# Moving the mask's row-by-column sum from VectorE to ScalarE, and a normalised image into the padded buffer, in a four-layer image kernel

### What is the reference?

```
def _get_mask(x, mask_weight, filt):
    mu_x, mu_y = _get_mu(x)                      # centre of mass of every channel, rounded
    m = |posX - mu_x| + |posY - mu_y|            # a row term plus a column term
    m = 1.0 - m * mask_weight
    m = maximum(m, -1.0)
    return where(filt == 1.0, m, 1.0)

_L0: conv3x3(maximum(x * mask(x), 0)) + bias
_L1, _L3: 2x upsample by a 12-tap filter, + bias, leaky relu, clip to +-256, 2x downsample
_L2: in-projection (1x1) to x and z; f1, f2, f3 at 28x28, 14x14, 7x7;
     four state-space branches: softplus, exp(delta * A), a scan over the pixels, layer norm; 
     their sum * silu(z), out-projection (1x1)

x = x + _L0(_gn(x));  x = x + _L1(_gn(x));  x = x + _L2(_gn(x));  x = x + _L3(_gn(x))
```

### What was edited?

Four edits, and new tables for SP, PE, ACT and DVE:

1. `mm` moves from DVE to ACT. In place of one DVE instruction over 28 x 28 pixels it is 28 ACT instructions of 28 pixels, one for each row, with the row's distance as bias. `mx` waits for them by a new semaphore.
2. `B_GN` normalises into the inside of `pad` in place of `g2`, and `in_proj` reads it there by rows. It waits for the convolution of the same sample; the next sample's convolution input waits for `f1` and `z`. The waits of the last filter's normalisation for `f1` and `z` go.
3. The convolution's weights get a semaphore of their own and come as two DMAs behind the seven small early loads; the first `conv` waits for it.
4. The tables are written anew.

```diff
-                                                  g2[:, c, half * HALF:(half + 1) * HALF], start=(c == 0), stop=(c == 1))
+                                                  pad[:, c, 1 + half * (HH // 2):1 + (half + 1) * (HH // 2), 1:WW + 1], start=(c == 0), stop=(c == 1))
...
-                            act.wait_ge(conv_sum, 4 * s)
+                            act.wait_ge(slot_full, max(full("f1", s - 1), full("z", s - 1)))
...
                     elif k == B_GN:
-
-                        act.wait_ge(turned, 4 * chunk_pass(FIRST, s, 1) + 4)
+                        act.wait_ge(conv_sum, 4 * (s + 1))
...
-                        if k == LAST_GN or s in (1, 2):
-
-                            n = min(s + 2, N_SAMPLES - 1) if k == LAST_GN else s - 1
-                            act.wait_ge(slot_full, max(full("f1", n), full("z", n)))
...
+                for c in range(NC):
+                    sp.dma_start(conv_w[:, c, :, :], t["conv_w"][:, c, :, :]).then_inc(s_conv, 16)
...
+                    if s == 0 and g == 0 and n == 0:
+                        pe.wait_ge(s_conv, 16 * NC)
...
+                def mm(s, c):
+
+                    act.wait_ge(mask_vec, 18 * s + 16 + c)
+                    for h in range(HH):
+                        ins = nc.scalar.activation(msk[:, h * WW:(h + 1) * WW], dist[:, 1, c, :], ACT.Identity, bias=dist[:, 0, c, h:h + 1])
+                    ins.then_inc(mask_rows, 1)
...
-                def mm(s, c):
-                    dve.wait_ge(mask_vec, 20 * s + 16 + 2 * c)
-                    nc.vector.tensor_tensor(img(msk[:, :]), dist[:, 0, c, :].unsqueeze(2).broadcast_to([P, HH, WW]),
-                                            dist[:, 1, c, :].unsqueeze(1).broadcast_to([P, HH, WW]), ALU.add).then_inc(mask_vec, 1)
...
                 def mx(s, c):
-                    dve.wait_ge(mask_vec, 20 * s + 17 + 2 * c)
+                    dve.wait_ge(mask_rows, 2 * s + c + 1)
```

Of the tables, the mask's line of ACT and of DVE as they were and are:

```diff
-lk.0.1.1@3 lk.0.1.2@3 gn.0.1@0 sb.1@1 lk.0.1.3@3 lk.0.1.4@3 da.0@1 lk.0.1.5@3 lk.0.1.6@3 ev.3@2 lc.3@2 dist@0
+lk.0.1.7@3 lc.3@2 dist@0 lk.0.1.8@3 mm.0@0 lv.3@2 relu.0@0 mm.1@0 ve.2@1 relu.1@0 sa.2@1 sb.2@1 da.1.0@1 da.1.1@1
```

More of the change, by code:

```diff
@@ L81 @@
 SP_ORDER = """
[L82 to L85, removed]
+cl.6@2 bl.8@2 spill@1 load@0 cl.8@2 cl.7@2 bl.9@2 bcw.0@1 bcw.1@1 bcw.2@1 bl.0@1 cl.9@2 cl.0@1 dl.0.2@1 bl.1@1
@@ L86 @@
+xl.0.2@1 xl.1.3@1 dl.1.3@1 store@3 cl.1@1 bl.2@1 back@2 xl.2.0@1 bl.3@1 xl.2.1@1 dl.2.2@1 dl.2.1@1 xl.2.3@1 xl.2.2@1
+cl.2@1 dl.2.0@1 dl.2.3@1 bl.5@1 cl.3@1 bl.4@1 cl.5@1 cl.4@1 bl.6@1 bl.7@1 dl.3.1@1 xl.3.1@1 xl.3.2@1 xl.3.3@1 xl.3.0@1
+dl.3.0@1 dl.3.3@1 dl.3.2@1
 """
 PE_ORDER = """
[L89 to L90 removed]
@@ L91 @@
[L91 to L95, removed]
@@ new lines @@
+conv.2.0@0 var.0@1 red.2@1 conv.2.1@0 red.3@1 conv.2.2@0 conv.2.3@0 conv.2.4@0 conv.2.5@0 conv.3.0@0 conv.3.1@0
+conv.3.2@0 conv.3.3@0 conv.3.4@0 conv.3.5@0 cen.1@1 gm1.1@2 gm1.2@0 yi.2@1 red.4@1 gm2.2@0 red.5@1 var.1@1
+turn.1.0.0@0 turn.1.0.1@0 turn.1.0.2@0 turn.1.0.3@0 turn.1.1.0@0 up.1.0.0@0 up.1.0.1@0 v.3@1 up.1.0.2@0 up.1.0.3@0
+down.1.0.0@0 up.1.0.4@0 down.1.0.1@0 up.1.0.5@0 up.1.0.6@0 down.1.0.2@0 down.1.0.3@0 up.1.0.7@0 turn.1.1.1@0
+down.1.0.4@0 up.1.0.8@0 down.1.0.5@0 down.1.0.6@0 turn.1.1.2@0 turn.1.1.3@0 down.1.0.7@0 up.1.1.0@0 up.1.1.1@0
@@ L119 @@
+tc.1.0.2@0 tc.1.0.3@0 tc.1.1.0@0 lv.1@1
 """
@@ L136 @@
-sp1.3@1 sp2.3@1 clip.1.0.6@0 clip.1.0.7@0 sp3.3@1 clip.1.0.8@0 sp4.3@1 sc.7.0@1 sc.7.1@1
+clip.0.0.2@3 clip.0.0.3@3 db.8@2 clip.0.0.4@3 clip.0.0.5@3 sc.9.1@2 sc.10.0@2 sc.10.1@2 hc.9@2 hc.10@2 clip.0.0.6@3
+clip.0.0.7@3 mix.2.0@2 db.9@2 clip.0.0.8@3 sp1.0@1 sc.11.0@2 sp2.0@1 clip.0.1.0@3 sp3.0@1 fin.0.0.0@3 clip.0.1.1@3
+fin.0.0.1@3 sc.11.1@2 clip.0.1.2@3 sp4.0@1 hc.11@2 mr.0.0@0 clip.0.1.3@3 mr.1.0@0 mr.0.1@0 clip.0.1.4@3 mr.1.1@0 ms@0
+mc@0 clip.0.1.5@3 sp1.1@1 mb@0 sp2.1@1 clip.0.1.6@3 clip.0.1.7@3 sp3.1@1 sp4.1@1 db.0@1 clip.0.1.8@3 sc.0.0@1 hc.0@1
```

81 lines of the change are left out of this document (39 added, 42 removed).

### What does the profiler show before the change?

The page is one execution under the profiler, slowest core; times in us unless marked ns, Lnnn a source line. Parts: engine busy times, 40 slices in busy tenths (PEclk is TensorE's granted clock), DMA queues, the critical chain, the costliest instruction groups (busy, mean ns, idle before and its releaser), DMA issues.

```text
span 6168.2 us, 87368 instructions
## 1 busy us (share of the span) xinstructions
PE 5670.2 (92%) x32332; PEld 3724.0 (60%) x32332; DVE 5789.3 (94%) x4684; ACT 4072.5 (66%) x7971; POOL 127.8 (2%) x69
## 2 busy tenths in 40 slices
...
GB/s 55 104 95 94 110 88 96 111 92 98 113 90 96 110 98 92 112 83 102 112 86 100 107 83 108 107 86 106 102 89 109 107 87 105 101 88 111 109 78 52
DMA packets 332404, 597.08 MB, mean 97 GB/s; under 512 B 105206, under 2 KB 174014, under 8 KB 331850
## 3 DMA queue, kind: packets, MB, share of 16 engines
...
## 4 chain that ended last, share of the span: by engine, by line
DVE 43%; PE 18%; issue 17%; ACT 15%; SPq 4%; DMA 2%; DVEq 0%; ACTq 0%
DVE hb L1242 17%; DVE hb L1257 8%; PE ps L639 4%; DVE hb L1225 4%; PE ps L675 3%; DVE ys L1113 3%; PE ps L658 2%; SPq L510 2%; PE ps L619 2%; DVE hb L1220 2%; PE ps L751 2%; ACT xp L858 2%; ACT da L1012 2%; ACT da L1007 2%; SPq L494 2%
## 5 line engine op out<-in xcount | busy, mean ns | idle before, releaser
L1242 DVE TENSOR_TENSOR_SCAN hb<-da,hb 128x1570 f32<-128x1570 f32 (+2 forms) x704 | 2336.6, 3345 | 91.7 <-ACT da L1012 90.2
L604 PE MATMUL ps<-pad,conv_w 128*128 128x392 f32 x4608 | 1577.3, 495 | 0.0
L604 PEld LDWEIGHTS ps<-pad,conv_w 128*128 128x128 f32 x4608 | 862.9, 189 | 635.6 <-issue 24.1
L658 PEld LDWEIGHTS ps<-down_k,ys 121*128 121x128 f32 x9216 | 1108.5, 192 | 153.3 <-issue 65.6
L639 PE MATMUL ps<-xt,up_k 123*121 123x256 f32 (+2 forms) x4096 | 1132.2, 415 | 27.1 <-ACT ys L898 19.1
L1257 DVE TENSOR_TENSOR hb<-hb,c_t 128x3136 f32<-128x3136 f32 (+1 forms) x384 | 1150.3, 3009 | 3.4
L658 PE MATMUL ps<-down_k,ys 121*128 121x121 f32 (+1 forms) x9216 | 1135.2, 274 | 0.4 <-DVE xb L1177 0.3
L1012 ACT ACTIVATE da<-delta_t,a_neg 128x784 f32<-128x784 f32 x1024 | 908.2, 945 | 170.7 <-DVE hb L1242 168.8
L898 ACT ACTIVATE ys<-ps 121x512 f32<-121x512 f32 x1152 | 659.4, 591 | 406.5 <-PE ps L639 271.5
L1225 DVE TENSOR_TENSOR hb<-dx_t,b_t 128x3136 f32<-128x3136 f32 x256 | 869.6, 3419 | 1.4
L639 PEld LDWEIGHTS ps<-xt,up_k 123*121 123x121 f32 x4096 | 639.8, 184 | 307.5 <-ACT ys L898 109.9
(11 more groups left out here) (136 smaller groups left out, 5479.5 us busy)
## 6 DMA issues: line engine op xcount, KB each, us to landing
b_t<-scr SPq DMA_DIRECT2D x256, 392.0 KB, 4.7
dx_t<-vc SPq DMA_DIRECT2D x256, 392.0 KB, 6.6
delta_t<-vd SPq DMA_DIRECT2D x256, 392.0 KB, 6.9
c_t<-scr SPq DMA_DIRECT2D x256, 392.0 KB, 4.0
...
```

Of the source, the lines that this page charges most:

```text
L604: mm = nc.tensor.matmul(ps[:, half, 0:HALF], conv_w[:, c, tap, m * P:(m + 1) * P], pad[:, c, r0:r0 + HH // 2, tap % 3:tap % 3 + WW], start ...
L658: mm = nc.tensor.matmul(img(ps[:, reg, 0:17 * WW])[:, h + h0:h + h1, w + w0:w + w1], ys[0:KP, y % NY, at + n * P:at + (n + 1) * P], down_k ...
L1242: nc.vector.tensor_tensor_scan(h, a, b, 0.0, ALU.mult, ALU.add).then_inc(scan_done, 1)
```

### What were the times without the change?

| | us |
|---|---|
| median of 3 runs | 6166.72 (6165.22 to 6172.53) |
| the profiled execution | 6170.05 |
| its span | 6168.2 |
| DVE busy / PE busy / ACT busy | 5789.3 / 5670.2 / 4072.5 |
| one round in steady state | 184.87 |

### What did the forecast say?

DVE was taken to bound, PE 6 us behind. Per round -1.8 + 3.6 - 1.1 - 1.2 = -0.5 us, -15 over 31 rounds, -17 with the start: 6166.7 to 6150 us, own range 6128 to 6175, whole range 6080 to 6228.

### Faster or slower?

New time over old: 0.9858, so faster.

The changed kernel takes 6080.45 us (median of 4 runs, 6078.79 to 6083.61), against 6166.97 for the kernel before (4 runs). The ratio is 0.9858, 95% interval 0.9845 to 0.987: 1.4% faster, 86 us in place of the 17 that were forecast. 6080.45 lies at the lower edge of the range given, 6080 to 6228, and well under the forecast's own 6128 to 6175.

What follows compares the result with a forecast made beforehand.

Steps and rivals of the forecast that it cites:

- The new wait at `mx.1`: DVE at the second `mx` waits for ACT's second block of sums: +3.6 us a round, bounds 0 and 5.9.
- The old waits: DVE's existing waits: `dist`/`mb` -1.1 us a round, scans and clip -1.2, POOL's collision 0.
- the sum leaves DVE: Two of 64 additions a round leave DVE: -1.78 us a round, 57 us over 32 samples at most.
- the wait of `mb`: DVE's wait behind `dist`, 1.5 us, falls to 0.4: -1.1 us a round, bounds -1.5 and +2.
- the waits of scans and clips: DVE's waits at two scans behind `da` and a clip behind the leaky relu, 2.1 us: -1.2 a round, bounds -2.1 and +3.
- Edit 1, what comes onto ACT: 56 small activations a round on ACT: 5.9 us a block, 11.7 us a round, free in throughput but not in latency.
- the product of POOL: POOL's multiplication slows a DVE scan beside it by 1.6 us a round; taken as unchanged, 0, bounds -1.6 and 0.
- Edit 2: Image in `pad` costs no instruction; PE's 3.3 and 1.0 us waits for it get older work, counted only through scans' and clips' waits.
- Edit 3: At the start, the convolution's weights come 6.6 us earlier, less 4.9 us for the first sum on ACT: net -1.7 us.
- the two signs under which the forecast called itself wrong: DVE's wait at `mx.1` under 1 us, or its waits elsewhere growing by more than 1 us.
- the relief arrives: Rival, chance 0.30: DVE's waits together stay at 3.6 us, giving 6109 us, or 6063 with another 1.5 us of old waits gone.
- Slower, the mask's chain takes the lead: Rival, chance 0.32: `conv.0.3`, 2.5 us later, delays the first filter on PE: +1.7 us a round, 6218 us.

Runs made afterwards that it cites:

- the filling undone: Changed kernel with `f1` on PE put ahead of two `down` products and one `up` product of an older sample: 6231.43 us, ratio 1.0092 to the kernel before.

### Why was the prediction wrong in size?

That the relief of the moved sum is given back as waiting is borne out: 54.5 us of work against 60.9 of idleness. What failed are two sizes. First the price of the move. The new wait at `mx.1` was charged to it in full, +3.6 against -1.8, so +1.8 a round; measured, the move is worth 0.0 (182.73 with it and without), because without it DVE waits 3.3 us a round for `red.1` right behind, a wait that the prediction had at nothing. Second the price of the new order, "The old waits": forecast -2.3, measured -2.9 (185.61 to 182.73 without the move). These two, 1.8 and 0.6, are the 2.4 us a round that are missing.

Counted by the prediction's own terms, from before to after, the same 2.4 lie so (us a round):

| step | forecast | measured |
|---|---|---|
| the sum leaves DVE | -1.8 | -1.7 (54.5 us over 32 samples) |
| the new wait at `mx.1` | +3.6 | +4.6 |
| the wait of `mb` | -1.1 | -1.4 |
| the waits of scans and clips | -1.2 | -3.4 (3.6 before, 0.2 for `red.1` after) |
| DVE's other work | 0 | about -1.0 (32.8 us over 32 samples) |
| the round | -0.5 | -2.9 |

- *Edit 1, what comes onto ACT; the new wait.* The mechanism is right. The block takes 5.94 us, the first `mx` is just met, and the second waits 3.66 in the round shown. The second `relu` ends at 3116.37, T+17.0, forecast T+17.1. But 3.66 is one round; the mean is 4.6 (50.3 in 10.9 rounds), so this term was 1.0 too small.
- *The old waits.* This step failed most, in its base and in its two values. The base was one round, 184.87 us long with 3.6 us of waits; the mean is 185.6 and 5.1. For the scans and the clip it found 2.1 us, where the mean is 3.6, so even its bound of "-2.1, all gone" was too narrow. Of them "I take -1.2, a little over half of it, by edit 2", and nothing is left. `mb` keeps 0.1, not 0.4. The sum of waits after, 4.9, is what 3.6 + 0.4 + 0.9 gives: it was met by luck, since the errors cancel, and the fall from 5.1 went unseen. That is 1.5 of the 2.4 us a round that are missing.
- *DVE's other work.* The rest, 0.9 a round. No term of the prediction stands for it, so it was put at nothing without a reason. It isn't the product of POOL, taken as unchanged, 0: that was right, 51.6 us in the scans before and 49.5 in L1257 and L1225 after. In the sums by shape the scans of 1570 values shrank from 1790.7 to 1733.7 us and the product L1220 from 128.6 to 109.3, while L1257 grew from 1088.1 to 1120.1, L1225 from 869.6 to 883.9 and L1194 from 62.1 to 76.9. Together that is 15 us less, the two collisions with POOL in it. Where the other half of the 32.8 lies stays open.
- *Edit 2.* "That is PE's time, and PE isn't the bound, so it counts through the scans' and clips' waits alone." That PE isn't the bound fits the runs, and the price was far too low: with the filling undone the round is 5.1 us longer, and DVE loses it at a clip. The 67 us at the lower clock aren't in its price either, and no run shows what they were worth.
- *Edit 3.* Right: -1.6 against -1.7.

Neither of the two signs under which the forecast called itself wrong came about: the wait at `mx.1` isn't under 1 us, and the waits elsewhere didn't grow. That the old waits vanish stood only under the rival, as DVE's idle time being no more than before, and that sign did come. Its chances have a slip too: half of 0.38 is 0.19, where its sum for "faster" takes 0.17.

Of the rivals, "the relief arrives" comes nearest in its number, 6109 or 6063, and a sign that was named for it is there: DVE's idle time in the span is 376 us, against 379. But its reason was wrong in its main term. The move of both sums is worth nothing: the new order without it is as fast. "Slower, the mask's chain takes the lead" is what the sum does in the old order, +4.2%, though by the first block and not the second. Both took the sum as the main edit, and so did the forecast; the main edit was the tables.

What stays open: which other placements of the new tables are needed beside the one undone here, and why the first block costs PE nothing there. PE's convolution starts 10.1 us behind `mb` in it (3109.51 against 3099.40), in place of 7.9, and PE's longest wait between them is 0.42 us; that later start is taken up by something which no run singled out.
